# Rebuilding the bridge between attention and the expert walk of a fused adaLN block

### What does this kernel compute?

```python
x = x + ga * attention(layernorm(x) * (1 + ca) + sa)      # x: (4, 512, 256) float32, 16 heads, 4 kv heads
h = layernorm(x) * (1 + cb) + sb
probs = softmax(h @ router_w.T)                            # 2048 tokens, 8 experts
w = top_p_weights(probs, 0.9)                              # experts up to a cumulated 0.9 keep their probability
for e in range(8):
    y = (silu(h @ gate_w[e].T) * (h @ up_w[e].T)) @ down_w[e].T     # 256 -> 512 -> 256
    out = out + y * w[:, e:e + 1]
x = x + gb * out
```

### Which lines change?

- Item 0's gathered rows are split on VectorE before the third group of attention sums of the last batch is finished and before the last third of expert 0's weights is split.
- The last batch's logits, choice and weights are worked out between items 1 and 2; item 3's input is split after the first token list's one-hot rows.
- Item 4's gather is issued before item 1's scatter. Items 0 to 3 alternate between y_last and y_sel, so that an output waits for the scatter two items back.
- Item 3's down products and its output move into the walk, behind item 4's gate and up products.
- The list of expert e+2 is summed and copied in the middle of expert e's first item; its one-hot rows are made one expert earlier.
- The weight loads wait for each of the three parts apart.

```diff
--- before.py
+++ after.py
@@ -312,14 +312,19 @@
                 sp.dma_start(x_all[:, b * TT:(b + 1) * TT, :],
                              x[b].rearrange("(t p) c -> p t c", p=P)).then_inc(x_in, 16)
-            def load_weights(e, apart=False):
-                for n in range(3):
-                    if n and apart:
-                        sp.wait_ge(w_loaded[n - 1], 16 * (e + 1))
-                    sp.dma_start(w_in[n][:, :].rearrange("p (k n) -> p k n", k=w_src[n].shape[2]),
-                                 w_src[n][e]).then_inc(w_loaded[n], 16)
-
-            load_weights(0)
+            def load_weight(e, n):
+                sp.dma_start(w_in[n][:, :].rearrange("p (k n) -> p k n", k=w_src[n].shape[2]),
+                             w_src[n][e]).then_inc(w_loaded[n], 16)
+
+            def load_next(e, n):
+
+                sp.wait_ge(w_ready, 3 * e + n + 1)
+                if n:
+                    sp.wait_ge(w_loaded[n - 1], 16 * (e + 2))
+                load_weight(e + 1, n)
+
+            for n in range(3):
+                load_weight(0, n)
             sp.wait_ge(modr_done, 2)
             sp.dma_start(mod_table[:, :], mod_small[0:B, :]).then_inc(mod_out, 16)
@@ -348,13 +353,15 @@
             for p in range(LAST):
                 store_rows(p)
-            for e in range(1, EXPERTS0 + 1):
-                sp.wait_ge(w_ready, e * 3)
-                load_weights(e, apart=True)
+            for n in range(3):
+                load_next(0, n)
+            load_next(1, 0)
+            load_next(1, 1)
             store_rows(LAST)
-            with sp.Fori(EXPERTS0 + 1, E) as e:
-                sp.wait_ge(w_ready, e * 3)
-                load_weights(e, apart=True)
+            load_next(1, 2)
+            with sp.Fori(EXPERTS0, E - 1) as e:
+                for n in range(3):
+                    load_next(e, n)
             sp.wait_ge(meta_ready, 1)
             items = sp.value_load(meta[0:1, 2, E - 1:E], min_val=EARLY + E, max_val=EARLY + ITEMS)
@@ -458,14 +465,14 @@
                 pool.wait_ge(scattered, GATES + 32 * m)
                 pool.tensor_copy(idx_out[:, :], idx_all[:, bass.ds(S * m, S)]).then_inc(out_listed, 1)
-            def scatter(m):
+            def scatter(m, sums=y_sel):
                 pool.wait_ge(consts, NCONST)
                 pool.wait_ge(out_listed, m + 1 + 1)
                 pool.wait_ge(y_ready, m + 1 + 1)
                 rows = LAST * N if isinstance(m, int) and m < EARLY else T
                 for k in range(S):
                     pool.indirect_dma_start(out_rows[0:rows, :], bass.IndirectOffsetOnAxis(ap=idx_out[:, k:k + 1], axis=0),
-                                            y_sel[:, k, :], None, compute_op=ALU.add).then_inc(scattered, 16)
+                                            sums[:, k, :], None, compute_op=ALU.add).then_inc(scattered, 16)
             pool.wait_ge(h_out, 16 * LAST)
@@ -484,13 +491,13 @@
             gather(3)
             pool.wait_ge(x2_out, 16 * LAST)
             write_list(0)
-            scatter(0)
-            write_list(1)
-            scatter(1)
+            scatter(0, y_last)
             pool.wait_ge(idx_ready, 1)
             pool.wait_ge(h_out, 16 * B)
             read_list(4)
             gather(4)
+            write_list(1)
+            scatter(1)
             def body_of_item(e, first, m):
                 if first:
@@ -500,7 +507,8 @@
                 read_list(m + 1)
                 gather(m + 1)
                 write_list(m - 2)
-                scatter(m - 2)
+
+                scatter(m - 2, y_last if e == 0 and first else y_sel)
             pool.wait_ge(meta_ready, 1)
             pool.wait_ge(x2_out, 16 * B)
@@ -675,8 +683,8 @@
                 round_weight(1, 1, 0)
                 round_weight(1, 1, 1)
                 gate(0, 1)
+                take_y(LAST)
                 round_input(1)
-                take_y(LAST)
                 round_hidden(0, 0)
                 round_hidden(0, 1)
                 round_weight(1, 1, 2)
@@ -684,29 +692,31 @@
                 gate(1, 0)
                 gate(1, 1)
                 round_input(2)
+                take_h(LAST, 0)
+                take_h(LAST, 1)
                 round_hidden(1, 0)
                 round_hidden(1, 1)
-                take_h(LAST, 0)
-                take_h(LAST, 1)
-
+
+                exp_of_logits(LAST)
                 gate(2, 0)
-                exp_of_logits(LAST)
                 gate(2, 1)
                 round_input(3)
                 round_hidden(2, 0)
                 round_hidden(2, 1)
+                copy_list(0)
                 gate(3, 0)
-                copy_list(0)
                 gate(3, 1)
-                round_hidden(3, 0)
-                round_hidden(3, 1)
                 act.wait_ge(meta_ready, 1)
                 copy_list(1)
                 round_input(4)
+                round_hidden(3, 0)
+                round_hidden(3, 1)
             def body_of_item(e, first, m):
                 gate(m, 0)
+                if first and e + 2 < E:
+                    copy_list(e + 2)
                 gate(m, 1)
                 act.wait_ge(up_ps, 2 * m + 2)
                 round_input(m + 1)
@@ -716,10 +726,10 @@
             def between_experts(e, before):
                 if e + 2 < E:
-                    copy_list(e + 2)
                     if e == 0:
                         act.wait_ge(h_out, 16 * B)
-                    act.wait_ge(down_ps, 2 * before + FREE)
+                    else:
+                        act.wait_ge(down_ps, 2 * before + FREE)
                     round_weights(e + 2, (e + 2) % 3)
             attention(body)
@@ -1125,15 +1135,13 @@
                 take_sums(LAST, 1)
                 take_early_lists()
                 finish_y(LAST, parity, 0, 1)
+                take_sums(LAST, 2)
+                finish_y(LAST, parity, 1)
                 split_weight(0, 0, 1)
-                gate_outputs(LAST)
-                finish_y(LAST, parity, 1)
-                take_sums(LAST, 2)
-                split_weight(0, 0, 2)
-                finish_y(LAST, parity, 2, 1)
+
                 dve.wait_ge(scores, B * UNITS)
+                split_input(0)
                 take_weights(0)
-                split_input(0)
             def places():
@@ -1205,9 +1213,17 @@
                                   a_hi[:, 2 * h:2 * h + 2, :].rearrange("p i t -> p (i t)").bitcast(F32),
                                   ALU.subtract).then_inc(a_split, 1)
-            def output(e1, m, into=y_sel, last=False):
+            def output(e1, m, before_walk=False, last=False):
+
+                early = isinstance(m, int) and m < EARLY
+                into = y_last if last or early and m % 2 == 0 else y_sel
                 dve.wait_ge(down_ps, 2 * m + 2 + FREE)
-                if not last:
+                if early:
+                    if m >= 2:
+                        dve.wait_ge(scattered, GATES + 32 * (m - 1))
+                elif before_walk:
+                    dve.wait_ge(scattered, GATES + 32 * (EARLY - 2))
+                elif not last:
                     dve.wait_ge(scattered, GATES + 32 * m)
                 dve.wait_ge(w_copied, m + 1)
                 for k in range(S):
@@ -1219,69 +1235,74 @@
             def last_batch_and_first_items():
                 parity = LAST % 2
                 take_sums(LAST, G - 1)
+                finish_y(LAST, parity, G - 2, 1)
+                split_weight(0, 0, 2)
                 finish_y(LAST, parity, G - 1)
                 product(0, 0)
+                gate_outputs(LAST)
+                product(0, 1)
                 split_input(1)
                 take_weights(1)
-                product(0, 1)
-                split_weight(1, 1, 0)
                 split_hidden(0, 0)
                 split_hidden(0, 1)
                 add_attention(LAST)
-                split_weight(1, 1, 1)
                 scale_rows(LAST)
                 product(1, 0)
                 shift_rows(LAST)
-                split_weight(1, 1, 2)
+                take_weights(2)
                 product(1, 1)
                 split_input(2)
-                take_weights(2)
+                split_weight(1, 1, 0)
+                split_weight(1, 1, 1)
                 split_hidden(1, 0)
                 split_hidden(1, 1)
-                output(1, 0)
-
-                product(2, 0)
+
                 take_logits(LAST)
                 stand_ahead(LAST)
                 choose_experts(LAST)
+                routing_weights(LAST)
+                output(1, 0)
+                product(2, 0)
+                split_weight(1, 1, 2)
                 product(2, 1)
-                split_input(3)
-                routing_weights(LAST)
                 places()
                 tiles_of_places(0, EXPERTS0)
                 rows_of_places(0)
+                split_input(3)
                 take_weights(3)
+                rows_of_places(1)
                 output(1, 1)
```

(51 more changed lines are left out.)

### What did one profiled run look like?

The page is one execution under the profiler, slowest core; times in us unless marked ns, Lnnn a source line. Parts: engine busy times, 40 slices in busy tenths (PEclk is TensorE's granted clock), DMA queues, the critical chain, the costliest instruction groups (busy, mean ns, idle before and its releaser), DMA issues. The chain is left out here.

```text
span 530.6 us, 9803 instructions
## 1 busy us (share of the span) xinstructions
PE 463.7 (87%) x3390; PEld 351.1 (66%) x3390; DVE 341.0 (64%) x789; ACT 258.0 (49%) x355; POOL 196.3 (37%) x233
## 2 busy tenths in 40 slices
PE   3855989998999999996999769699998999999982
PEld 3333324344443545444899769699997999999982
DVE  3388496569767976677889455575654648555451
ACT  2313677975877588585443143253532535333230
POOL 1037113003000200012244334756666657676744
PEclk9965999999999999998999789799999999999998
DMA  8500323801001100115336326666565474545443
GB/s 270 176 1 1 65 57 27 123 12 40 2 1 41 41 2 19 62 42 145 96 118 154 75 38 180 164 169 140 115 178 81 100 182 72 95 90 100 84 72 40
DMA packets 30784, 46.00 MB, mean 87 GB/s; under 512 B 3588, under 2 KB 22276, under 8 KB 30728
## 3 DMA queue, kind: packets, MB, share of 16 engines
q0 software_dynamic: 11936, 22.50, 23.3%
q1 hardware_dynamic: 18792, 22.77, 13.8%
HBM read 34.44 MB, written 12.93 MB: 89 GB/s over the span
## 5 line engine op out<-in xcount | busy, mean ns | idle before, releaser
L601 ACT ACTIVATE probs<-psS 128x1024 f32<-128x1024 f32 x128 | 123.2, 1028 | 24.0 <-PE psS L1382 23.7
L1615 PE MATMUL psS<-hs_hi,w_hi 128*128 128x256 f32 x400 | 115.2, 288 | 6.4 <-DVE hs_lo L1186 3.8
L1615 PE MATMUL psS<-hs_lo,w_hi 128*128 128x256 f32 x400 | 114.0, 285 | 0.0
L1615 PE MATMUL psS<-hs_hi,w_lo 128*128 128x256 f32 x400 | 113.9, 285 | 0.0
L467 POOL DMA_INDIRECT out<-y_sel,idx_out x48 | 82.5, 1718 | 43.4 <-DVE y_sel L1215 29.6
L1615 PEld LDWEIGHTS psS<-hs_hi,w_hi 128*128 128x128 f32 x400 | 77.0, 193 | 7.9 <-issue 7.7
L1615 PEld LDWEIGHTS psS<-hs_lo,w_hi 128*128 128x128 f32 x400 | 77.2, 193 | 0.0
L1615 PEld LDWEIGHTS psS<-hs_hi,w_lo 128*128 128x128 f32 x400 | 77.1, 193 | 0.0
L453 POOL DMA_INDIRECT h_sel<-h_rows,idx_in x50 | 56.8, 1136 | 46.5 <-DVE sel L1192 19.3
L1481 PE MATMUL psY<-probs,v_aug 128*32 128x512 f32 x512 | 69.1, 612 | 0.0
L653 ACT ACTIVATE silu_g<-psS 128x512 f32<-128x512 f32 x50 | 29.7, 598 | 70.4 <-PE psS L1615 68.4
(11 more groups left out here) (199 smaller groups left out, 722.0 us busy)
## 6 DMA issues: line engine op xcount, KB each, us to landing
w_in<-gateT SPq DMA_DIRECT2D x8, 512.0 KB
w_in<-upT SPq DMA_DIRECT2D x8, 512.0 KB
w_in<-downT SPq DMA_DIRECT2D x8, 512.0 KB
h_rows<-h_nat SPq DMA_DIRECT2D x4, 528.0 KB, 3.6
x_all<-x SPq DMA_DIRECT2D x4, 512.0 KB, 5.1
h_rows<-mod_table POOLq DMA_DIRECT2D x4, 512.0 KB
out<-x_all SPq DMA_DIRECT2D x4, 512.0 KB, 3.0
mod_rows<-mod_table SPq DMA_DIRECT2D x3, 512.0 KB, 5.0
```

The costliest lines, as they stand in the source:

```text
L601: act.activation(probs[:, gk % 4, 2 * pair:2 * pair + 2, :], psS[:, pair, :, :], ACT.Exp, scale=ATT_SCALE).then_inc(probs_done, 1)
L1615: mm = pe.matmul(ps[:, i * SW:(i + 1) * SW], w, v[:, k, :], start=at == 0, stop=at == 3 * KC - 1)
```

### How long did it take before?

| | before |
|---|---|
| median of 3 runs (lowest to highest) | 534.62 us (531.24 to 535.70) |
| the profiled execution: its own time, its span | 532.31 us, 530.6 us |
| TensorE matmul busy | 463.7 us, 87% |
| VectorE busy | 341.0 us, 64% |
| ScalarE busy | 258.0 us, 49% |
| GpSimd busy | 196.3 us, 37% |
| mean granted TensorE clock | 0.95 of full speed |

### What did the forecast say?

The prediction took hand-overs, not TensorE's work, to bound the kernel where the change acts. Its terms, 13 + 2 - 3 = 12 us off, took 534.6 to about 522 us, with a range of 513 to 531 us.

### Faster or slower?

Faster: a run takes 3.4% less time than it did.

| | before | after |
|---|---|---|
| median of 4 runs (lowest to highest) | 534.25 us (531.24 to 535.70) | 515.14 us (514.49 to 517.36) |
| ratio, with its 95% interval | | 0.9661 [0.9624, 0.9698] |
| the profiled execution: its own time, its span | 532.31 us, 530.6 us | 515.67 us, 513.9 us |

The kernel became 19.1 us faster by the medians, 16.7 us by the spans of the two profiled executions.

What follows compares the result with a forecast made beforehand.

Steps and rivals of the forecast that it cites:

- Held by hand-overs, not by TensorE's work: Where the change acts: hand-overs hold the kernel; 30 us of stretches after the bridge contain 16.6 us idle time and slow clock.
- 13 of the 16.6 us in three stretches are recovered: Three 10 us stretches after the bridge: 13 us of 16.6 us recovered, since gathers still share DMA engines with weight loads.
- The second output buffer stops VectorE from waiting for a scatter: After the bridge: the second buffer removes VectorE's wait for a scatter; part of the 13 us, with no size of its own.
- About 2 of the 2.7 us ahead of item 0: TensorE's wait at item 0: splitting its rows ahead of the sums recovers about 2 of 2.7 us.
- A new gap of 2 to 3 us at item 3, behind the first list: In the bridge: item 3's input split stands behind the first list's one-hot rows, a new TensorE gap of 2 to 3 us.
- The other side: Bridge and after: gap over 5 us, clock falls, gathers bunched with weight loads; 537 us, no chance of its own given.

### Why was the prediction right, and where it was off?

The forecast was 522 us; measured were 515.1 us, inside its range and on its side, but 7 us below its point: 19.1 us gained where 12 were forecast.

**The main cause.** For the same 796 matmuls, from item 0's transposes to item 9's, TensorE was idle for 17.4 us before and 7.4 us after, and ran the rest at a mean granted clock of 0.97 instead of 0.90, worth 4.8 us. The causes form one chain through the engines, and five links of it were measured by putting each back alone. The issue of item 4's gather ahead of item 1's scatter costs most when undone (522.8 us, 7.7 us more). Then come VectorE's order ahead of item 0 and the weight loads that wait part by part (6.4 us each), the second output buffer (4.6 us, of which the trace shows about 1 us as the buffer's own) and the early lists (3.5 us). Each is uncertain by 2 to 3 us, and the first three can't be ranked: by the ends of their profiles, with what differs ahead of the bridge taken off, the gather order costs 6.6 us, the weight loads 6.7 and VectorE's order 5.7. The five add up to 28.6 us, more than the gain of 19.1: they are not independent, and a link put back also brings slow clock back.

**"Held by hand-overs, not by TensorE's work": right.** TensorE's busy time changed by 1%, its waits for gathered rows fell from 9.6 to 0.8 us.

**"13 of the 16.6 us in three stretches are recovered": near in size, in part by luck, and incomplete in cause.** From the end of item 2's gate and up products to item 9's transposes TensorE gained 11.77 us (81.24 us before, 69.47 after). Without the new gap in between, which cost 3.18 us, that is 14.95 us recovered. But the step counted three stretches of 10 us, and the one from 305 to 315 us, with 62 matmuls, had lost time as well. At the step's own rate of 9.2 matmuls a microsecond, the 50 us from 295 to 345 us had lost 19.9 us with 277 matmuls; the changed kernel has 405 there and loses 6.0. So a smaller share came back (an estimate from these counts: 13.9 of 19.9 us), out of a larger loss.

The step named the gather, the moved down products, the buffer and the lists. It did not name the weight loads, except as traffic that keeps a rest from being recovered. They are a link of their own: early lists alone on the kernel before took 533.3 us beside 533.8, since TensorE then waited 5.5 us at item 8 behind weights that had been asked for too late. What the prediction read as one removable wait after another was a chain in which the next link was hidden behind the first.

**"The second output buffer stops VectorE from waiting for a scatter": right that there was such a wait, but the buffer is not what removed most of it.** In the kernel before VectorE stood 9.8 us ahead of item 3's output, which had to wait for the scatters of item 2, issued at 305.1 and 307.0 us, and TensorE's wait of 3.3 us for one-hot rows followed from it. With one buffer put back in the changed kernel VectorE stands only 1.0 us there. The rest went with other parts. The move of item 3's down products and output is the one that touches that output directly, but what it brings by itself was not tried, so this stays open.

**"About 2 of the 2.7 us ahead of item 0": the term that was mis-sized.** The wait itself behaved as forecast, 2.7 to 0.7 us. But by the end of item 2's gate and up products TensorE is 4.9 us ahead (279.69 to 274.80 us). Two things were left out of the term. VectorE's new order also gets the sums of the third group out earlier, so that a wait of TensorE for them (1.4 us before, 1.5 us with the old order put back) is gone. Behind the wait of 2.7 us, 15 of item 0's matmuls ran 0.21 us apart instead of 0.12, which is 1.4 us more; behind 0.7 us none did. Another 0.3 us is only a difference between the two executions, there already at 202 us, and some 0.4 us was lost again up to item 2. With VectorE's old order alone put back, item 0 starts 4.0 us later, items 1 to 5 4.9 us later, and the kernel takes 6.4 us more.

**"A new gap of 2 to 3 us at item 3, behind the first list": right in place, and in size only with the slow clock.** The step expected TensorE to stand at item 3's input split. It stood at the one-hot rows ahead of that split, for 1.66 us, and the split was ready in time. Then 16 matmuls ran 0.21 us apart instead of 0.12 (1.5 us), which the step had not named. Together they cost 3.2 us.

**The other side did not come.** It was 537 us: the gap longer than 5 us, the clock falling inside the bridge, and gathers bunched with weight loads. The gap was 1.66 us. The clock did fall inside the bridge (0.86 from 275 to 285 us), for those 16 matmuls. A wait behind weight loads did remain, 2.4 us at item 8.

The sum as measured on the two traces: 4.89 - 3.18 + 14.95 = 16.66 us, against 2 - 3 + 13 = 12 forecast. Of the difference 2.9 us are the start and 1.95 us the recovery, less 0.2 us for the gap. The last 2.45 us up to 19.1 lie between the profiled executions and the medians (before profiled at 532.3 with a median of 534.3, after at 515.7 with 515.1).

The Trainium skill, "DMA: Bandwidth & Descriptors", section "Issuing engine by pattern", gives indirect transfers to GpSimd, and its section "SWDGE vs HWDGE vs iDMA" the accumulating ones as well. The traces agree: gathers and accumulating scatters stand on one engine, one after the other, at 1.1 and 1.8 us each on average in the changed kernel. A result needed at once stood behind one that could wait, and that order was one of the costliest links.

### What carries over to other kernels?

Where TensorE's idle time sits behind gathers, follow the queue of the engine that issues them: a transfer whose result is needed next goes ahead of one that only has to be done some time. After finding the wait to remove, look for what would wait next with that one gone; a prefetch whose slots come free one by one should be asked for one by one. A lead won early can be kept to the end, as the 4.9 us of item 0's earlier start were here, or be gone two items later, as the 4.9 us of the early lists on the kernel before were: it depends on what waits next. And a gap of 1.7 us cost 3.2 us, since the clock fell behind it.

### What did the runs show of the hardware?

The clock can fall where the code did not change. With only GpSimd's order changed at item 4, the profile has a slower stretch of attention 80 us ahead of it. The window from 196 to 208 us of the changed kernel:

```profile
196.00:208.00 12.00, 11.79 (x90) 5.78 (x88) 8.24 (x24) 9.92 (x13) 0.00 (x0) 1.00 0.00 0
```

and of that run:

```profile
196.00:208.00 12.00, 11.79 (x74) 5.18 (x74) 7.59 (x23) 8.43 (x12) 0.00 (x0) 0.86 0.00 0
```

The clock was 1.00 and 0.86 at the same busy time of 11.79 us, with 90 and 74 matmuls, and everything behind came about 2.1 us later; the run with one output buffer shows the same. So a single profile carries some 2 us of luck, and small differences are read only from a common point on. After idle times of nearly the same length the clock did either. Ahead of items 7 and 8 it stayed at 1.00 behind 2.36 us (the changed kernel), 2.62 us (VectorE's old order) and 2.24 us (the old gather order); behind 2.57 and 2.42 us (weight loads that wait for all three parts) and 2.87 us (one output buffer) some 15 matmuls each time ran 0.21 us apart. A shorter one can do it too. The changed kernel's clock of 0.83 from 305 to 315 us stands behind 0.84 us of idle time and the small matmuls of a list; with the old gather order the same place had 0.85 us of idle time and no slow matmul behind it.

The Trainium skill, "TensorE: Matmul & The Clock Gate", section "What's actually happening", says that the gate is set by how busy the engine has been, and that the same kernel shows different numbers of slow matmuls from run to run. The walk agrees with the first: every stretch of slow matmuls there stands behind idle time. With the second it fits that waits of nearly the same length had slow matmuls behind them in some profiles and none in others, though these are profiles of different kernels. For the fall in the attention no profile here shows a cause.
